# The first bf16 residue of queries and keys: subtracted on GpSimd from a second copy that ScalarE makes, instead of on VectorE

## The edit

ScalarE copies the bank twice: rounded into the first part, as before, and unrounded into `res`. GpSimd then subtracts the first part from `res` in place, ahead of the two passes that it already makes. VectorE's subtraction is gone. The transposes that use the bank next wait for the two copies, not for the subtraction.

```diff
@@ GpSimd
             def parts(b, p):
+                pool.wait_ge(part1_ready, 2 * b + 2)
+                tt(res[p][:, :], res[p][:, :], part[p][:, 0, :], ALU.subtract).then_inc(res1_ready, 1)
                 pool.wait_ge(res1_ready, b + 1)
                 pool.wait_ge(qk_saved, past(SAVES * (b - 1)))
                 tt(part[p][:, 1, :], res[p][:, :], zero[:, 0:1].broadcast_to((P, 2 * S)), ALU.add).then_inc(part2_ready, 1)
@@ ScalarE
                 act.wait_ge(qkT_filled, b + 1)
                 act.wait_ge(qk_saved, past(SAVES * (b - 1)))
                 copy(part[p][:, 0, :], m0[:, :]).then_inc(part1_ready, 1)
+                copy(res[p][:, :], m0[:, :]).then_inc(part1_ready, 1)
@@ VectorE
-            def residue1(b, p):
-                dve.wait_ge(part1_ready, b + 1)
-                dve.tensor_tensor(res[p][:, :], m0[:, :], part[p][:, 0, :], ALU.subtract).then_inc(res1_ready, 1)
...
-                if there(G):
-                    residue1(G, g_)
                 reduce(0, 4)
@@ TensorE
             def xnT_(b, p, i):
                 pe.wait_ge(xn_ready, 2 * b + 2)
-                pe.wait_ge(res1_ready, upto(b, B))
+                pe.wait_ge(part1_ready, upto(2 * b, 2 * B))
```

## What the kernel has to compute

```python
xn = layernorm(x)                                  # x: 16 batches x 256 tokens x 128
x  = x + landmark_attention(xn) + block(xn)
# inside block: y = rmsnorm(xn)
q = rope((y @ Wq.T) split in 16 heads of 8)
k = rope((layernorm(y @ Wdkv.T) @ Wuk.T) split in 16 heads of 8)
attn = softmax(causal(q @ k.T / sqrt(8)))          # per batch and head, 256 x 256
h = xn + (attn @ v) @ Wo.T
block = h + moe(rmsnorm(h))                        # 4 experts, the best one for each token
```

## The kernel as it stood

| | before |
|---|---|
| time, median of 3 (range) | 516.66 us (516.26 to 517.27) |
| the profiled execution: its time, its span | 514.44 us, 512.7 us |
| busy in the span: TensorE, VectorE, ScalarE, GpSimd | 437.2, 338.2, 298.9, 284.4 us |
| busy from 231 to 254 us (one step): TensorE, VectorE, ScalarE, GpSimd | 22.04, 17.50, 15.06, 14.34 us |
| granted TensorE clock in that stretch | 1.00 of full speed |
| subtraction on VectorE (L897), first to last of four from 207.8 us | 0.681 to 0.687 us each |
| GpSimd's two passes over 512 columns in `parts` | 1.03 and 1.16 us |
| `tensor_scalar` L842, 64 columns: shortest, median, longest of 32 | 301, 496, 764 ns |
| `tensor_scalar` L828, 128 columns: shortest, median, longest of 32 | 327, 342, 346 ns |
| longest wait of TensorE for the keys' transfer from 340 to 403 us | 2.0 us |
| its wait for them at 45.11 us, when the first scores start | 2.29 us |

### One profiled run, no edit

The page is one execution under the profiler, slowest core; times in us unless marked ns, Lnnn a source line. Parts: engine busy times, 40 slices in busy tenths (PEclk is TensorE's granted clock), DMA queues, the critical chain, the costliest instruction groups (busy, mean ns, idle before and its releaser), DMA issues. The chain is left out here.

```text
span 512.7 us, 14201 instructions
## 1 busy us (share of the span) xinstructions
PE 437.2 (85%) x4597; PEld 330.8 (65%) x4597; DVE 338.2 (66%) x1121; ACT 298.9 (58%) x866; POOL 284.4 (55%) x428
## 2 busy tenths in 40 slices
PE   0576899999999999999999999999988820999993
PEld 0255676776776666776776666776756510999993
DVE  4436778686878778686878778686776332566662
ACT  0243566666766666666766666666645611777871
POOL 4255455646557574846557574846523331477774
PEclk9997999999999999999999999999999965899997
DMA  7615434234251524244252524234251323333330
GB/s 199 128 28 121 110 81 107 74 77 131 50 147 46 128 75 107 77 94 130 52 135 58 129 74 108 80 81 121 50 143 30 105 103 82 96 99 105 106 87 18
DMA packets 42604, 48.31 MB, mean 94 GB/s; under 512 B 8833, under 2 KB 35526, under 8 KB 42028
## 3 DMA queue, kind: packets, MB, share of 16 engines
q1 hardware_dynamic: 36828, 37.71, 29.4%
q0 software_dynamic: 2656, 6.31, 3.5%
q10 hardware_dynamic: 3056, 3.48, 3.1%
HBM read 31.73 MB, written 15.55 MB: 92 GB/s over the span
## 5 line engine op out<-in xcount | busy, mean ns | idle before, releaser
L864 DVE TENSOR_REDUCE nmax<-ps_max 128x2 f32<-128x512 f32 (+1 forms) x192 | 130.3, 686 | 76.6 <-PE ps_max L1128 75.0
L644 ACT ACTIVATE prob<-ps_exp 128x512 f32<-128x512 f32 x192 | 114.9, 600 | 60.3 <-PE ps_exp L1128 59.9
L1128 PE MATMUL ps_max<-kst,qst 128*128 128x128 bf16 (+1 forms) x768 | 76.2, 221 | 6.4 <-DMA kst<-k_parts 5.3
L1128 PE MATMUL ps_exp<-qst,kst 128*128 128x128 bf16 (+1 forms) x768 | 75.1, 219 | 0.2 <-DMA qst<-mT 0.2
L1128 PE MATMUL ps_pv<-prob,vals 128*32 128x128 f32 (+1 forms) x1024 | 67.9, 338 | 0.0
L1128 PEld LDWEIGHTS ps_max<-kst,qst 128*128 128x128 bf16 (+1 forms) x768 | 57.4, 100 | 13.7 <-DMA kst<-k_parts 6.2
L442 POOL TENSOR_TENSOR kh<-eqk,sk 128x256 f32<-128x256 f32 x16 | 9.8, 614 | 87.4 <-DVE sk L854 87.4
L1128 PEld LDWEIGHTS ps_exp<-qst,kst 128*128 128x128 bf16 (+1 forms) x768 | 55.0, 98 | 3.1 <-issue 0.4
L518 POOL DMA_INDIRECT by_expert<-rows,slot_u x32 | 33.7, 1052 | 29.0 <-DVE slot_u L940 24.0
L1128 PE MATMUL ps_max<-mask,ident 128*128 128x150 bf16 (+1 forms) x192 | 48.2, 251 | 0.0
L1128 PE MATMUL ps_exp<-mask,ident 128*128 128x150 bf16 (+1 forms) x192 | 48.2, 251 | 0.0
(11 more groups left out here) (176 smaller groups left out, 1039.8 us busy)
## 6 DMA issues: line engine op xcount, KB each, us to landing
qst<-q_parts SPq DMA_DIRECT2D x96, 96.0 KB
kst<-k_parts SPq DMA_DIRECT2D x96, 96.0 KB
tile_in<-by_expert SPq DMA_DIRECT2D x35, 128.5 KB, 2.1
q_parts<-part SPq DMA_DIRECT2D x16, 192.0 KB
k_parts<-part SPq DMA_DIRECT2D x16, 192.0 KB
x_in<-in_x SPq DMA_DIRECT2D x16, 128.0 KB, 2.3
q_parts<-part SPq DMA_DIRECT2D x16, 128.0 KB
prob<-in_w SPq DMA_DIRECT2D x2, 1024.0 KB, 4.8
```

Source lines behind the costliest of these rows:

```text
L644: act.activation(dst, src, ACT.Exp).then_inc(exp_ready, 1)
L864: dve.tensor_reduce(dst, src, axis=AX.X, op=ALU.max, negate=True).then_inc(max_read, 1)
L1128: return pe.matmul(o_, lhsT, rhs, start=start, stop=stop)
```

## Expected

TensorE was taken to set the loop's pace, busy 22.04 of 23.00 us. 516.7 + 7.7 (loop) + 0.3 (start) = 524.7; predicted 524.5 us, 8 times in 10 between 517.0 and 528.0.

## Measured

Change in run time: +1.8%.

| | before | after |
|---|---|---|
| time, median (range) | 516.96 us (516.26 to 517.78), 4 runs | 526.67 us (523.67 to 527.60), 4 runs |
| ratio, 95% interval | | 1.0177 (1.0133 to 1.0221) |
| span of the profiled execution | 512.7 us | 524.7 us |
| busy: TensorE, VectorE, ScalarE, GpSimd | 437.2, 338.2, 298.9, 284.4 us | 437.7, 352.4, 308.2, 302.7 us |
| the pair of instructions that normalises `xn`, in the loop | 0.60 us | 2.26 to 2.56 us |

A forecast was written before the change was run, and what follows sets the result against it.

The forecast's parts named there:

- VectorE's relief is worth nothing: In the loop: 0.68 us taken from VectorE per batch saves nothing by itself, since TensorE sets the pace.
- ScalarE's copy is absorbed: In the loop: ScalarE pays about 0.60 us more per batch and has waits to absorb it.
- the normalisation would be held, and how long: VectorE's xn pair in the loop meets GpSimd's subtraction and next pass; if its second half waits, xn comes at 255.5 us.
- The size in the loop: TensorE's transposes of xn start 0.7 us later in each of 11 batches with the scatter before: 7.7 us.
- the start: First batch's parts come about 1.0 us later, TensorE's later wait for the keys' rotation takes back about 0.7: +0.3 us.
- The strongest case for the other side: Normalisation not held, parts stored 0.3 us sooner shorten TensorE's wait for the keys' transfer: about 516.3 us; chance of faster 0.09.

## Looking back

### Why the prediction was right, and where a term was off

**The main cause, measured.** The kernel became 1.8% slower (526.67 us for 516.96) because GpSimd's new subtraction of 1.17 us runs at the same time as VectorE's two instructions that normalise `xn`, and those aren't done until GpSimd is done with the subtraction and with the pass behind it: 2.26 to 2.56 us per pair in the loop instead of 0.60. TensorE, the busiest engine, waits for them. With the same work on the same engines, but the subtraction held back until the normalisation is done, the kernel took 517.73 us (ratio to before 1.0040, 1.0013 to 1.0068), and the pair 0.60 us.

**That VectorE's relief is worth nothing.** The prediction said that 0.68 us less per batch on VectorE saves nothing while TensorE is busy 22.04 of 23.00 us. So it was: the two large waits of TensorE in the loop (5.8 us for ScalarE's `vals`, 3.8 us for VectorE's `chosen`) kept their sums. One wait of 0.7 us for the keys' transfer is gone, but the step that had it took 23.09 us, as long as its neighbours.

**That ScalarE's copy is absorbed.** Right in the loop: with that copy alone added to the kernel before, eleven batches took 253.8 us, and 253.9 without.

**That the normalisation would be held, and how long.** The prediction read from one place ahead of the loop that two such instructions ended 0.04 us behind two of GpSimd, and took from it that one is let through at the end of each. In the loop the pair now ends 0.08 us behind GpSimd's second instruction. That one is let through at the end of each is a reading of the records: they end 0.02 to 0.10 us behind GpSimd's, less than the 0.3 us that one takes alone, so what VectorE does in the meantime isn't shown. With only one idle pass of GpSimd put beside the pair in the kernel before, the pair took 1.29 us, not 2.26: one instruction was held, the other free. The Trainium skill, SBUF — State Buffer, Who interferes with whom, says that VectorE and GpSimd share one pair of SBUF ports, that a VectorE instruction in a mode with two ports, which `tensor_scalar` can enter, contends for it, and that the loser blocks for the other's whole instruction; this case's traces agree, with 1.29 us beside one pass and 2.26 beside two, though no row shows the mode. By the same section an instruction with two SBUF inputs contends as well with a GpSimd instruction that reads SBUF; the trace agrees, with 2.33 us for the pair as scalar_tensor_tensor, and 527.04 us for that kernel.

**The size in the loop.** Forecast 0.7 us in each of 11 batches, 7.7 in all. Measured 262.0 - 253.9 = 8.1 us, 0.74 each. The subtraction was taken as 1.03 us and was 1.17. The 0.74 is a mean of eight steps that lost 0.66 on average and three that lost 0.95; in those three the pair's record starts 0.19 us ahead of the subtraction, while GpSimd's scatter still runs, and takes 2.55 us. The prediction had no such difference, so that its mean comes so near is in part luck.

**The term that was mis-sized: the start.** The prediction limited the hold to the 11 batches ahead of which GpSimd scatters, and gave the start only +0.3 us, from the first batch's later parts. But the three earlier steps are held too: their pairs took 2.29, 1.49 and 1.64 us. TensorE waited 1.24 us for the first of them (1.67 in a repeat), hardly for the others (0 and 0.17 us). Its transposes behind that wait started at 53.87 us, 52.76 in the repeat, against 51.62 before. With the subtraction held back until the normalisation is done they started at 51.90. So the late first parts cost the 0.3 us that were forecast, and the hold that was left out another 0.9 to 2.0 (in the second of these traces the first scores, too, were 0.8 us later). With the first batch done the old way the first scores came at 45.23 us instead of 45.95, but TensorE then waited 2.12 us for the held `xn`, and its transposes started at 52.37; that kernel took 526.01 us, the changed one beside it 525.29.

How much of this lasts to the end isn't settled. At the start of the loop the kernel after is 2.2 us behind the kernel before (95.5 for 93.3; +1.7 in the repeat). But the kernel in which nothing is held is 2.0 us behind there too, because the granted clock was 0.71 over 12 us on the way. Such stretches lie elsewhere in each trace and hide a cost of this size.

**The rest.** The forecast was 524.5 us in 517.0 to 528.0, 2.2 us below the measured 526.67. The two traces are 12.0 us apart, the medians 9.7: the execution of the kernel before that was profiled took 514.44 us, and its median is 516.96. Loop and start make 8.1 + 2.2 = 10.3 of the 12.0; 1.3 of the remaining 1.7 lie in a stretch of TensorE at a lower clock (below). The strongest case for the other side, a normalisation that isn't held at all, is excluded by every trace with GpSimd beside it.

### What to carry to other kernels

Before moving work from VectorE to GpSimd, look in the timeline at what VectorE does in the slot that GpSimd will fill: here a short fp32 instruction from SBUF to SBUF (`tensor_scalar` and `scalar_tensor_tensor` were run) was stretched to the end of GpSimd's, and two in a row to the end of two. What counts is whether somebody waits for it; then an explicit wait that puts GpSimd behind it (here one line, from 1.8% slower than before to 0.4%) is cheaper than the overlap. A new wait also costs less than its length where the engine had been idle for a moment at that place: here 0.20 us of each was already there.

### What the runs showed of the hardware beyond that

**GpSimd loses nothing where VectorE is held.** Its second pass starts 0.08 us behind the subtraction (235.82 + 1.17 = 236.99, then 237.07), the same gap as where VectorE is out of the way (257.18 + 1.15 = 258.33, then 258.41, in the kernel that waits for the normalisation), although one of VectorE's instructions ends there (in the step at 188 us at 189.56, 0.02 us behind the subtraction).

**TensorE's clock fell behind one wait and not behind another.** Both kernels wait for the last transfer of the keys, 1.96 us before and 2.17 us after. Behind it the granted clock stays at 1.00 before, and is 0.57 on average over 4 us after, a part of it at 1.2 instead of 2.4 GHz. The same stretch of work, in windows of the kernel before and after:

```profile
382.70:386.70 4.00, 3.78 (x53) 2.52 (x51) 2.71 (x8) 2.33 (x5) 0.98 (x1) 1.00 0.48 85
```

```profile
393.00:397.00 4.00, 4.00 (x39) 2.68 (x38) 2.02 (x7) 1.73 (x4) 0.99 (x1) 0.57 0.41 86
```

The columns are the window, its length, the busy times of TensorE, its weight load, VectorE, ScalarE and GpSimd with their instructions, the granted clock, the DMA share and GB/s. TensorE is busy all the time after, with 39 instructions instead of 53. From the same product (382.69 before, 392.94 after) to the same later one (385.35, 396.88) it needs 3.94 us instead of 2.66: 1.3 us lost with no instruction changed. That the wait is 0.2 us longer doesn't explain it by itself. Over the eight traces the clock fell behind waits of 1.63, 2.06, 2.11, 2.17 and 2.37 us, and not behind 1.09, 1.90 and 1.96. The shortest of the five, in the kernel with ScalarE's copy alone, is shorter than two of the three without a fall. What decides it is open.
